# Second round of a hybrid block's expert layer: one load of the expert per step on VectorE, and the last group's routing moved to later steps

### Which function is being tuned?

```python
t = x * rsqrt(mean(x * x) + RMS_EPS) * norm_weight        # x is layer-normed before
gate_scores, expert_idx = top_k(t @ gate_w.T, 2)          # 8 experts, 2 per token
weights = softmax(gate_scores)
for each expert e:                                        # HIDDEN 256
    h = gelu(t @ W1[e].T + B1[e]);  o = h @ W2[e].T + B2[e]
    out += combine[:, e] * o
return x + out
```

### What was edited?

For groups 2 to 4 VectorE reads the expert of a step from memory into a register once, when it copies that step's W1, and keeps it for the addition of the bias two steps later. In group 2 the roots of the last normalisation go from ahead of the steps to between steps 0 to 2; the turns and logits of the last two quads move by two steps, the picks by two, TensorE's counts from after step 11 to after step 15, VectorE's reading of them likewise, the bases, ranks, slots and step table by three. ScalarE's exponential of group 4 moves behind all expert steps, and the three operations that make probabilities of it go out of `route_bases` for group 4, to between the last two groups' combines.

```diff
@@ TensorE, group 2
-                        if m == 4:
+                        if m == 6:
                             turn_quad(14, 6)
-                        if m == 6:
+                        if m == 8:
                             logit_quad(14, 7, 3 * P)
                             turn_quad(15, 6)
-                        if m == 8:
+                        if m == 10:
                             logit_quad(15, 7, 3 * P)
-                        if m == 11:
+                        if m == 15:
                             count(4, 7)
@@ ScalarE, group 2
-                        if m == 1:
+                        if m == 3:
                             norm_quad(14)
-                        if m == 3:
+                        if m == 5:
                             norm_quad(15)
-                        if m == 4:
+                        if m == 6:
                             copy_quad(14, 6)
-                        if m == 6:
+                        if m == 8:
                             copy_quad(15, 6)
                         if m >= 8:
                             residual(m - 8)
-                        if m == 12:
-                            exponential(4)
...
             for q in range(2, len(GROUPS)):
                 experts(q)
+            exponential(4)
@@ VectorE
                 link(V.tensor_tensor(base[:, :], ends[:, :], cnt_f[:, :], ALU.subtract))
+                if q < 4:
+                    route_probs(q)
+
+            def route_probs(q):
+
+                g = GROUPS[q]
+                n, own = g.tiles, slice(g.t0, g.t0 + g.tiles)
                 dve.wait_ge(r_exponential, q + 1)
                 link(V.tensor_scalar(m1[:, 0:n], ex[:, 0:n], 1.0, None, ALU.add))
...
+                kept = {}
+
+                def expert_of(m):
+                    return dve.value_load(step_exp[0:1, q, bass.ds(m, 1)], min_val=0, max_val=E - 1)
+
                 def copy_w1(m, j):
-                    e = dve.value_load(step_exp[0:1, q, bass.ds(m, 1)], min_val=0, max_val=E - 1)
+                    e = expert_of(m)
+                    if q >= 2:
+                        kept[m] = e
                     wait(dve, e_gelu_done, n0 + m - (W_BUFS - 1))
...
-                    e = dve.value_load(step_exp[0:1, q, bass.ds(m, 1)], min_val=0, max_val=E - 1)
+                    e = kept.pop(m) if q >= 2 else expert_of(m)
                     dve.wait_ge(e_down_done, n0 + m + 1)
...
                     f_moments(6)
-                    f_roots(6)
-                    f_refine(6)
-                    f_set(6)
                     for m in range(steps):
                         step(m, m % E_UNROLL)
                         if m == 0:
                             copy_logits(12, 7, 3 * P)
+                            f_roots(6)
+                        if m == 1:
+                            f_refine(6)
                         if m == 2:
                             copy_logits(13, 7, 3 * P)
-                        if m == 6:
+                            f_set(6)
+                        if m == 8:
                             copy_logits(14, 7, 3 * P)
-                        if m == 8:
+                        if m == 10:
                             copy_logits(15, 7, 3 * P)
                             dve.wait_ge(f_logits_copied, QUADS)
-                        if m == 9:
+                        if m == 11:
                             route_first(4)
-                        if m == 10:
+                        if m == 12:
                             route_second(4)
-                        if m == 11:
+                        if m == 15:
                             route_counts(4, 7)
-                        if m == 13:
+                        if m == 16:
                             route_bases(4)
-                        if m == 14:
+                        if m == 17:
                             route_ranks(4)
-                        if m == 15:
+                        if m == 18:
                             slots_of(4, 0)
-                        if m == 16:
+                        if m == 19:
                             slots_of(4, 1)
-                        if m == 17:
+                        if m == 20:
                             route_steps(4)
...
             for c in range(GROUPS[3].tiles // QUAD):
                 combine(3, c)
+            route_probs(4)
             for c in range(GROUPS[4].tiles // QUAD):
                 combine(4, c)
```

More of the change, by code:

```diff
@@ L1485, in route_bases @@
                 g = GROUPS[q]
-                n, own = g.tiles, slice(g.t0, g.t0 + g.tiles)
+                n = g.tiles
                 link(V.tensor_tensor_scan(tile_inc_all[:, 0:E * n], not_first[n][:, :], tile_tot_all[:, 0:E * n], 0.0,
@@ L1610, in experts @@
                     combine_after = {13: 0, 15: 1, 22: 2}
-                    straight(0, E_UNROLL, E_UNROLL, step)
-                    for m in range(E_UNROLL, steps):
+                    for m in range(steps):
                         step(m, m % E_UNROLL)
```

### What did one profiled run look like?

The page is one execution under the profiler, slowest core; times in us unless marked ns, Lnnn a source line. Parts: engine busy times, 40 slices in busy tenths (PEclk is TensorE's granted clock), DMA queues, the critical chain, the costliest instruction groups (busy, mean ns, idle before and its releaser), DMA issues.

```text
span 996.7 us, 22371 instructions
## 1 busy us (share of the span) xinstructions
PE 768.8 (77%) x6527; PEld 593.7 (60%) x6528; DVE 577.3 (58%) x1712; ACT 563.1 (56%) x1378; POOL 578.8 (58%) x619
## 2 busy tenths in 40 slices
PE   1955853699998779898799997899796999878400
PEld 1534432699897666565466664566495898777300
DVE  6785695233335547858767768767744433444532
ACT  1334533477676458576488865687565677555200
POOL 5401777777477797887600000477773656777774
PEclk9965877799999989999799999999998999999855
DMA  9940111456565411111000000011243555555632
GB/s 263 375 204 6 50 53 51 136 185 186 154 187 162 133 57 55 31 36 52 1 1 3 2 2 2 25 52 55 79 146 99 158 178 167 163 155 162 182 93 76
DMA packets 80198, 104.03 MB, mean 104 GB/s; under 512 B 14408, under 2 KB 67552, under 8 KB 78432
## 3 DMA queue, kind: packets, MB, share of 16 engines
q1 hardware_dynamic: 62976, 68.97, 21.8%
q0 software_dynamic: 16384, 33.59, 11.1%
q10 hardware_dynamic: 736, 0.21, 0.1%
HBM read 46.09 MB, written 56.62 MB: 103 GB/s over the span
## 4 chain that ended last, share of the span: by engine, by line
PE 51%; POOL 16%; DVE 13%; issue 12%; ACT 5%; DMA 2%; DVEq 0%; POOLq 0%; SPq 0%; ACTq 0%
PE ps L735 15%; PE ps L747 14%; POOL tok_rows L531 12%; PE ps L855 4%; PE ps L726 4%; POOL got L546 3%; PE ps L876 3%; PE ps L860 2%; DVE stats L1376 1%; PE ps L807 1%; DVE t_rows L1668 1%; PE ps L887 1%; DMA x<-in_L_attn_a_x 1%; PE ps L715 1%; DVE yq L1387 1%
## 5 line engine op out<-in xcount | busy, mean ns | idle before, releaser
L531 POOL DMA_INDIRECT tok_rows<-t_rows,slot x192 | 187.7, 978 | 256.1 <-DVE slot L1515 198.2
L546 POOL DMA_INDIRECT got<-exp_rows,slot x256 | 247.0, 965 | 98.2 <-issue 86.4
L1076 ACT ACTIVATE hT<-ps,w1s 128x256 f32<-128x256 f32 x336 | 140.9, 470 | 119.2 <-PE ps L735 119.2
L735 PE MATMUL ps<-tT,w1s 128*128 128x256 f32 x672 | 179.2, 390 | 33.8 <-issue 27.9
L747 PEld LDWEIGHTS ps<-w2T,hT 128*128 128x128 f32 x1344 | 178.7, 194 | 12.0 <-issue 3.2
L747 PE MATMUL ps<-w2T,hT 128*128 x1344 | 180.6, 278 | 1.4 <-ACT hT L1076 0.7
L1548 DVE TENSOR_TENSOR o_sb<-ps,b_all 128x256 f32<-128x256 f32 x168 | 71.3, 425 | 157.3 <-PE ps L747 146.4
L735 PEld LDWEIGHTS ps<-tT,w1s 128*128 128x128 f32 x672 | 117.1, 194 | 48.1 <-issue 31.1
L1668 DVE TENSOR_TENSOR t_rows<-ps,causal 128x1024 f32<-128x1024 f32 x64 | 78.2, 1221 | 41.8 <-PE ps L855 41.4
L1540 DVE COPY w1s<-w1T 128x258 f32 x168 | 55.9, 333 | 71.7 <-issue 59.6
L876 PE MATMUL ps<-t_rows,vx 128*32 128x128 f32 x2048 | 70.6, 279 | 20.5 <-DVE t_rows L1668 17.0
(11 more groups left out here) (192 smaller groups left out, 1197.3 us busy)
## 6 DMA issues: line engine op xcount, KB each, us to landing
ts<-tok_rows SPq DMA_DIRECT2D x168, 128.0 KB
exp_rows<-o_sb SPq DMA_DIRECT2D x168, 128.0 KB
tok_rows<-got SPq DMA_DIRECT2D x13, 1024.0 KB, 13.4
got<-exp_rows,slot POOLq DMA_INDIRECT x256, 2.5
out_x<-x SPq DMA_DIRECT2D x8, 512.0 KB, 4.3
tok_rows<-t_rows,slot POOLq DMA_INDIRECT x192, 2.2
got<-in_L_ffn_w SPq DMA_DIRECT2D x1, 1024.0 KB, 11.0
tok_rows<-got,slot POOLq DMA_INDIRECT x64
```

Of the source, the lines that this page charges most:

```text
L531: pool.indirect_dma_start(tok_rows[g.bank], bass.IndirectOffsetOnAxis(ap=slot[:, k, t:t + 1], axis=0), row_of(q, i), None).then_inc(scatte ...
L546: pool.indirect_dma_start(got[:, k, t % HT, :], None, exp_rows[g.bank], bass.IndirectOffsetOnAxis(ap=slot[:, k, t:t + 1], axis=0)).then_in ...
L735: last = nc.tensor.matmul(ps[:, 2 + b, c * SLOTS:(c + 1) * SLOTS], w1s[:, j, c * P:(c + 1) * P], tT[:, b, :], start=True, stop=True)
L1076: last = nc.scalar.activation(hT[:, b, c, :], ps[:, 2 + b, c * SLOTS:(c + 1) * SLOTS], ACT.Gelu, bias=w1s[:, j, HID + c:HID + c + 1])
```

### How long did it take before?

| | before |
|---|---|
| median of 3 runs | 994.68 us (993.78 to 1001.96) |
| profiled execution, its time | 998.46 us |
| profiled execution, its span | 996.7 us |
| PE, DVE, ACT, POOL busy | 77%, 58%, 56%, 58% |
| chain that ended last | PE 51%, POOL 16%, DVE 13%, issue 12% |
| mean granted TensorE clock | 0.906 |

### What happened to the run time?

Change in run time: -0.7%.

Nineteen runs of each kernel give 990.91 us after and 997.75 us before; the ratio is 0.993, 95% interval 0.9907 to 0.9952. The change makes the kernel 0.7% faster, about 7 us.

A forecast was written before the change was run, and what follows sets the result against it. GpSimd's 128 gathers, started after group 2's stores, set the end. Gains of 7.5 us (routing) and 1.7 (start), less about 1, were put at about 8.5 us earlier stores, from 994.68 to 986.2 us; range 982.5 to 990.5.

The forecast's parts named there:

- main mechanism: GpSimd's 128 gathers at 1.26 us follow their start, which waits for group 2's stores; gathers start 8 to 9 us earlier.
- the base: Median of three runs of the kernel before, 994.68 us, from which the forecast time was counted down.
- the routing stretch: Group 2, steps 9 to 21: 37.7 us, 14.0 over undisturbed; 6 to 7 us of delay remain, 7.5 us gained.
- the start: Group 2, first steps: 1.7 us gained by moving the roots, about 1 us given back in steps 0 to 2.
- The scatter: Group 4's scatters behind group 2's slots: first slots near 772 us, 2 us earlier; scatters and landing end near 816.
- the way to a slower kernel: Three later steps move slots 10 us later, the scatter delays the gathers: 995 to 997 us; over 1% slower 0.04.
- The table loads: ScalarE in group 2's reordered stretch: two loads, 1.28 us each, go with the stall and slow clock; no separate gain given.
- The last two groups: After each combine TensorE waits for the weight copy, which still needs its own load; the saved load is worth nothing.

### Why the forecast's main mechanism held, and its range missed the time

The forecast was 986.2 us, 982.5 to 990.5, from a median of 994.68 us: 0.85% less. Measured were 990.91 us and a ratio of 0.993 (0.9907 to 0.9952), which holds the forecast ratio of 0.9915. The time lies 0.41 us above the range.

**The main cause of the gain** is that group 2's expert steps end earlier, and with them the last store that GpSimd waits for before 128 gathers at 1.26 us each. It comes from two parts of about the same size. With one load of the expert per step, VectorE's routing steps lose the 0.55 us ahead of the addition of the bias; with two loads put back into the changed kernel the first gather came 4.48 us later and the ratio was 0.9991 (0.9954 to 1.0027). With room between picks and counts, TensorE no longer stands 4.75 us for the picks; with that room alone taken out the stall was 3.70 us, the gather 3.68 us later and the ratio 0.9964 (0.9932 to 0.9995). The exponential put back between the steps, with the probabilities made there too, cost 1.15 us.

**The step that failed first is the base.** All was counted down from 994.68 us, the median of three runs; nineteen gave 997.75 us. Of the 4.71 us between forecast and time, 3.07 us are the base, and 1.64 us the gain (6.84 us between the medians instead of 8.48). The part of the program ahead of the change alone varied by 6.84 us between eight profiles (first weight copy of group 2 at 719.34 to 726.18 us), and the three runs themselves, 993.78 to 1001.96, had shown that spread. On the two chips of the experiments the kernel before had medians of 1001.11 us (35 runs) and 1001.39 us (21 runs). On the base of 997.75 us the same forecast gain of 8.5 us would have given 989.25 us, and a range as wide, 985.6 to 993.6 us, would have held the time. The gain's own sum was off as well: its terms, 7.5 us in the routing stretch and 0.7 us at the start, make 8.2 us and not 8.5.

**The routing stretch was sized well.** The forecast gave 7.5 us to the stretch of steps 9 to 21. It went from 37.72 to 29.67 us, 8.05 us less. Counted from the first weight copy of group 2, as are all places of steps below, the first gather gained 5.14 us: 8.05 us here, less 2.20 us lost up to step 9, 0.26 us from step 21 to the last step and 0.45 us behind it. How the gain divides was not foreseen. From step 4 to step 22 the kernel before took 52.10 us, with the single load alone 48.37 us, with the new places and two loads 47.70 us, with both 43.50 us: 3.73 and 4.40 us alone, 8.60 us together, so the two parts nearly add up. With two loads in the new places TensorE waits in seven of the routing steps ahead of its product with W1, 7.15 us in the sum of the waits of its timeline, with one load in four of them, 3.35 us: there most of what the second load costs shows as TensorE's waits.

**The start was wrong in sign.** Forecast was 0.7 us gained up to step 2: 1.7 us as the roots no longer stand ahead of the steps, less 1 us for the roots between the steps. At step 10 the profiled run was 1.48 us later than before. The 1.7 us were not there: with the roots alone put ahead of the steps again, at the same clock, the first addition started at 8.22 us against 8.21 us, for in both it waits for TensorE. And the roots between the steps cost more than 1 us: with them ahead, step 2 came 0.55 us earlier, step 4 and step 8 each 1.58 us, and the first gather 1.65 us (96.87 against 98.52 us). The forecast looked at VectorE and left out who waits for the roots: ScalarE stood 1.23 us for the norm that now ends behind step 2, and TensorE behind it. What is left nearly cancels: with the single load alone, whose start had the low clock, step 10 came at 32.47 us instead of 31.49 us, and with everything but the roots changed, at the same low clock, at 31.39 us.

The clock at the start was not the change's doing: in seven of eight profiles, among them one with the order of the kernel before and only the loads changed, and one with the loads and the roots as in the kernel before, TensorE's granted mean in the 10 us from the first weight copy is 0.66, with stretches at 0.50, which is 1.2 GHz, the lower of its two levels, and the first addition of the bias starts near 8.2 us; only the profile of the kernel before has 1.00, which is 2.4 GHz, and 6.64 us. In the 6 us ahead TensorE was equally busy in all eight, 3.29 to 3.46 us, while the first rows came in. So the one profile of the kernel before showed a better start than the others, which would make the comparison of the two traces (5.14 us at the first gather) smaller than that of the times (7 us). Whether the low start is the usual one in the timed runs of the kernel before, and whether the 1.7 us would show at the full clock, no run showed.

**The scatter came later than forecast.** The forecast had the first slots near 772 us, 2 us earlier than before, and both scatters and stores done near 816 us. The scatters began at 774.28 us and the gathers at 817.86 us; before, the scatters began at 774.91 us. But the first weight copy stood 2.25 us earlier in the profile after, and from that copy the scatters began 1.62 us later than before (54.94 against 53.32 us), so that the time in the trace came near the forecast is in part luck. With the roots ahead of the steps they began at 53.24 us: the roots between the steps account for the delay, and without them the scatters would have stood where they did before, not 2 us earlier. Nor did they come 10 us later, the way to a slower kernel that the forecast named. What comes last has turned: in the kernel before and the three variants with either two loads or the old places, the first gather starts 3.3 to 3.5 us after the start of the last addition of the bias, and 4.38 us or more after the start of the last scatter; in the changed kernel and the three variants with one load and the picks in their new places it is 3.73 to 3.83 us after the addition and 3.98 to 4.11 us after the scatter. From these distances I read that the scatter now ends last, by about 0.4 us; no run moved the scatter alone. If so, a faster step behind step 18 would bring nothing more without earlier slots.

**The table loads** were counted as a loss that goes, not sized. The Trainium skill, "ScalarE: Activation LUTs", section "What ACT_TABLE_LOAD costs", gives about 1.28 us for the load and about 1.38 us more for a drain at each switch. The trace agrees with the first, 1.28 us; of a drain it shows nothing, for the loads began 0.02 to 0.03 us after ScalarE's operation ahead of them had ended, and the two switches, put back with the exponential and the probabilities, delayed the gathers by 1.15 us in all.

**The last two groups** were told rightly: from the first gather to the end the span took 171.5 us before and 171.6 us after, though their 48 steps also have one load now.

### What carries over to other kernels?

Where a queue with a fixed rate ends the program, look for what starts it, and count only what moves that start; here 128 gathers pass every microsecond of group 2 on to the end. A small wait that stands in many steps of an in-order engine (here a load of 0.55 us) can be worth as much as a single large stall: alone they brought 3.73 and 4.40 us in the routing steps, together 8.60 us. Before moving work between steps, find the engine that reads its result, not only the one that is relieved. And give a forecast's base the spread that its runs show: three runs lay 3 us beside nineteen.

### What was not expected of the hardware?

The clock at the start of group 2: with the same instructions ahead of it, and TensorE busy for 3.3 to 3.5 of the 6 us ahead in all eight, seven profiles show a granted mean of 0.66 in the 10 us from the first weight copy and one shows 1.00. The first product with W1 there took up to 2.04 us for its four matmuls, and 1.10 us in that one. A single profile can show either.
